# Three-head graph-attention layer: the first head's centring folded into its weights, the norm passes put on chosen steps, the softmax done in one step

## The chip, the cores and the metric

One core of a Trainium2 chip runs the whole program in one launch. The metric is the device time of a launch in microseconds (us); the figure quoted is the median of the runs of one kernel. The engines are named as in the profile: PE (TensorE, matmuls and transposes), PEld (its weight loads), DVE (VectorE), ACT (ScalarE), POOL (GpSimd) and SP (SyncE, which here only issues DMAs). They run side by side and meet at semaphores.

## The reference, cut to what matters

Four graph layers follow each other over 50,000 nodes with 64 features and 50,000 edges sorted by destination. Each ends in `x = layernorm(x + layer(x))`, the last in a form of its own. The change is in the last one, a transformer convolution with three heads, whose outputs go one after the other through a layer norm with `gamma` and `beta`:

```
def _transformer_conv(x, src, dst, edge_attr, Wq, bq, Wk, bk, Wv, bv, We, Wskip, bskip):
    ...
    logits = jnp.sum(q[dst] * ke, axis=-1) / jnp.sqrt(jnp.float32(d))
    m = jax.ops.segment_max(logits, dst, num_segments=n)
    ex = jnp.exp(logits - m[dst])
    den = jax.ops.segment_sum(ex, dst, num_segments=n)
    alpha = ex / den[dst]
    msg = (v[src] + e) * alpha[:, None]
    out = jax.ops.segment_sum(msg, dst, num_segments=n)
    return out + x @ Wskip.T + bskip
...
s = jnp.zeros((X.shape[0], D), X.dtype)
for i in range(K):
    out = _transformer_conv(X, src, dst, edge_attr, Wq[i], ...)
    s = _layer_norm(s + out, gamma[i], beta[i])
return jax.nn.relu(s)
...
x = _layernorm(x + _L3_gnn_ref(x, edge_index, edge_attr_2, ...), axis=-1)
```

So every node gets four norms one after the other: i = 0, 1, 2 for the heads, and i = 3 for the last line, on `x + relu(s)`. Head 0 starts from s = 0, so its norm is taken of `out` alone.

## The kernel before

The function `transformer` does this last layer. The 50,000 nodes are 500 tiles of S = 100 nodes; each tile has a window of K = 128 edge slots. Two tiles are a pair (250 pairs, one for each **step** of the loops), 10 pairs are a **group** of GT = 20 tiles (GP = 10 steps, NG = 25 groups). Each engine runs its own loop over the steps `st`, written out in full, with waits on semaphores and no other tie between the loops. Below, n is the step's number within its group, `st % 10`.

What one step does, engine by engine:

- PE: in even steps `turn_rows` transposes gathered rows (L2093); `spread` multiplies the node rows `xg` by the one-hot `hotT` into `pD` (L2103); at n = 0 `turn_logits` (L2146), at n = 2 `turn_alpha` (L2154); `sums(st - 14)` adds up the weighted messages of the pair 14 steps back into `pO` (L2135, L2136); `products(st)` makes logit products and values in `pY` (L2112); in odd steps `turn_x` (L2124).
- ACT copies PSUM out: `rowsT` (L2185), `xd` (L2191), `o` (L2210), `value` (L2197), `xT` (L2203); it also does `exps` (L2214), the squares of the norms (L2225), and `root`, ln and exp for one over the square root (L2230, L2232), in the order of the program.
- DVE: one-hots at n = 2, 7 (`hotT`, L2283) and n = 3, 8 (`hot`, L2288); `weigh(st - 13)` makes the weighted values `vw` (L2327); `dots(st)` (L2299, L2302) makes the pair's logits from `pY` and `xd`; then the softmax and the norm passes that are due.
- POOL: in even steps the gather of four tiles of rows (a copy, L2048, and four indirect DMAs, L2051), then, where a head's norm is due, `scale_and_add`: times gamma (L2058) and plus the next head (L2061) or beta (L2066).
- SP: `load_rel` fetches rows for `hotT` (L2025), `load_x` the 20 tiles of `xg` for one group (L2030).

The softmax of a group is in two halves: `maxima` (L2307 to L2309) at n = 0 after `dots`, `weights` (L2313 to L2318) at n = 1 after `dots`. `turn_alpha` on PE at n = 2 waits for the result `al`, and `copy_alpha` on ACT (L2220) follows it.

A norm pass i of a group is, in this order: `centre` on DVE (sum L2346, mean L2347, subtraction L2348), `square` on ACT, `variance` on DVE (L2353, L2354), `root` on ACT, `normalise` on DVE (L2360 to L2365), `scale_and_add` on POOL. The function `norm_at` puts the passes at an even pace of four steps. With CHAIN = 24, group g has `centre` and `square` of pass i at step 10g + 24 + 4i, `variance` one step on, `normalise` two on, `scale_and_add` three on. In pass 3 `centre` first adds the residual, `sq = max(cen, 0) + xg` (L2344), and then raises the semaphore `s_res` (L2345).

The node rows `xg` have XG = 4 buffers, one for a group. A buffer is read by `spread` and `turn_x` in its own group and once more by that residual addition. `load_x` of group g writes the buffer that group g - 4 had:

```
def load_x(g):
    if g >= XG:
        sp.wait_ge(s_res, g - XG + 1)
    sp.dma_start(xg[:, g % XG, :, 0:D], tiles(x, g * GT, GT)).then_inc(s_xg[g % XG], 16)
```

and `spread(p)` waits for it with `pe.wait_ge(s_xg[p // GP % XG], 16 * (p // GP // XG + 1))`. Two more waits come up later: `spread(p)` waits for `s_Ds`, the copy of `xd` of the step before, and `sums` waits for `s_vw`, the weighted values.

Of the kernel before, what the change touches and what calls it, by code (L numbers as in the profile page):

```python
# [23 lines left out]
ALU = mybir.AluOpType  # L24
# [6 lines left out]
D = 64  # L31
W = D + 1
H = 3
# [155 lines left out]
def wide(ap, shape):  # L189
    return ap.to_broadcast(shape)  # L190
# [734 lines left out]
S = 100  # L925
# [993 lines left out]
def transformer(k, x, out):  # L1919
# [11 lines left out]
    LB = 14  # L1931
    CHAIN = LB + GP
    Y3 = H * W
    STEPS = PAIRS + LB + 20
    with k.stage() as ctx:
# [22 lines left out]
        wyv = sb(ctx, "wyv", [F3, Y3 + HD])  # L1958
        ws = sb(ctx, "ws", [W, HD])
        late = sb(ctx, "late", [W, H - 1, D])  # L1960
        gamma = sb(ctx, "gamma", [S, H, D])
# [25 lines left out]

        def norm_at(st, first):

            g, n = divmod(st - CHAIN - first, GP)  # L1990
            found = []
            for back in range(2):
                if 0 <= g - back < NG:
                    i, rest = divmod(n + back * GP, 4)
                    if rest == 0 and i < H + 1:
                        found.append((g - back, i))
            return found
        centred = [x_ for st in range(STEPS) for x_ in norm_at(st, 0)]
        summed = [x_ for st in range(STEPS) for x_ in norm_at(st, 1)]
        norms = [x_ for st in range(STEPS) for x_ in norm_at(st, 2) if x_[1] < H]  # L2000
        scaled = [x_ for st in range(STEPS) for x_ in norm_at(st, 3) if x_[1] < H]

# [8 lines left out]
        with nc.Block() as block:  # L2011
# [30 lines left out]
            def _(pool):  # L2042
# [26 lines left out]
                for st in range(STEPS):  # L2069
                    if st % 2 == 0 and st // 2 + RQ < QUADS:  # L2070
                        gather(st // 2 + RQ)
                    for g, i in norm_at(st, 3):
                        if i < H:
                            scale_and_add(g, i)

            @block.tensor
            def _(pe):
                pe.wait_ge(s_w, 16 * len(loads))
                for i in range(H):
                    pe.matmul(pY[0][0:F3, 0, i * W:(i + 1) * W], wk[:, i, :], wq[:, i, :], start=True, stop=True)  # L2080
                    pe.transpose(pY[1][0:F3, 0, i * D:(i + 1) * D], nat[:, i, 0:F3], k.ident[0:D, 0:D])
                    ins = pe.transpose(pO[0:W, i * D:(i + 1) * D], nat[:, i, F3:F3 + W], k.ident[0:D, 0:D])
                ins.then_inc(s_fold, 1)
                pe.wait_ge(s_one, 2)
                pe.wait_ge(s_c, 2)

# [88 lines left out]
            def _(act):  # L2175
# [46 lines left out]
                def square(g, i):  # L2222
                    n = centred.index((g, i)) + 1
                    act.wait_ge(s_cen, n)
                    act.activation(sq[:, g % 2, :, :], cen[:, g % 2, :, :], ACT.Square).then_inc(s_sq, 1)  # L2225

# [11 lines left out]
                for st in range(STEPS):  # L2238
                    p = st - LB
                    if st % 2 == 0 and st // 2 + 1 < QUADS:  # L2240
                        copy_rows(st // 2 + 1)
                    if st < PAIRS:
                        copy_spread(st)
                    g, n = divmod(st, GP)
                    if n == 2 and 1 <= g <= NG:
                        copy_alpha(g - 1)
                    if 0 <= p < PAIRS:
                        copy_out(p)
                    if st < PAIRS:
# [9 lines left out]
                    if (st - CHAIN) % GP == 5 and 0 <= (st - CHAIN - 15) // GP < NG and st >= CHAIN + 15:  # L2259
                        store((st - CHAIN - 15) // GP)  # L2260

            @block.vector
            def _(dve):
                dve.memset(rows[:, :, :, D + 2:F3], 1.0).then_inc(s_one, 1)
                dve.memset(xg[:, :, :, D:W], 1.0).then_inc(s_one, 1)
# [64 lines left out]

                def centre(g, i):
                    b = g % 2
                    if i == 0:
                        dve.wait_ge(s_Os, (g + 1) * GP)
                        if g >= 2:
                            dve.wait_ge(s_out, 16 * (g - 1))
                        cur = o[:, b, :, 0:D]
                    else:
                        cur = sq[:, b, :, :]
                    if 0 < i < H:  # L2340
                        dve.wait_ge(s_next, scaled.index((g, i - 1)) + 1)
                    if i == H:
                        dve.wait_ge(s_next, scaled.index((g, i - 1)) + 1)
# [4 lines left out]
                    dve.tensor_tensor(cen[:, b, :, :], cur, wide(mean[:, b, :].unsqueeze(2), [S, GT, D]), ALU.subtract).then_inc(s_cen, 1)  # L2348

                def variance(g, i):  # L2350
                    b = g % 2
                    dve.wait_ge(s_sq, centred.index((g, i)) + 1)
                    link(dve.tensor_reduce(ssq[:, b, :], sq[:, b, :, :], AX.X, ALU.add))  # L2353
                    dve.tensor_scalar(ssq[:, b, :], ssq[:, b, :], 1.0 / D, EPS, ALU.mult, ALU.add).then_inc(s_var, 1)  # L2354

                def normalise(g, i):
# [5 lines left out]
                    link(dve.tensor_scalar(t, t, -0.5, 1.5, ALU.mult, ALU.add))  # L2362
                    link(dve.tensor_tensor(r, r, t, ALU.mult))
                    done = s_norm if i < H else s_y
                    dve.tensor_tensor(cen[:, b, :, :], cen[:, b, :, :], wide(r.unsqueeze(2), [S, GT, D]), ALU.mult).then_inc(done, 1)  # L2365
                one_hots_T(0)
                for st in range(STEPS):
# [14 lines left out]
                    for c, i in norm_at(st, 0):  # L2382
                        centre(c, i)
                    for c, i in norm_at(st, 1):
# [403 lines left out]
```

## Time and profile before

| what | value |
|---|---|
| median of 3 runs | 5497.77 us (5484.13 to 5499.58) |
| the profiled execution: its time | 5492.27 us |
| its span in the trace | 5486.9 us |
| PE busy | 4573.5 us, 83% |
| DVE busy | 3648.1 us, 66% |
| POOL busy | 3138.4 us, 57% |
| ACT busy | 1463.8 us, 27% |
| mean granted clock of PE | 0.592 of full speed |

The span runs from the first to the last instruction that the trace holds; the time of an execution is 5.4 us more than the span here. The layer of the change runs from about 3440 us to the end. Times in the rows are counted from the start of the span. "Busy" is time inside instructions; of a wait the profile names the engine and line that ended it. A granted clock of 0.5 is 1.2 GHz, 1.0 is 2.4 GHz.

### The profile page before, as it was taken

The numbers are of one execution on the slowest core, as the hardware profiler recorded it, in microseconds if no ns is written. First come the engines' busy times: TensorE is split into PE (matmuls) and PEld (weight loads), VectorE is DVE, ScalarE is ACT, GpSimd is POOL, SyncE is SP. The second block draws the span as 40 slices with busy tenths as digits, with TensorE's granted clock in tenths as the row PEclk, the third lists the DMA queues.
The fourth block names the chain that finished last, engine by engine and source line by source line (L and its number), as shares of the span: only waits on it lengthen the run. The fifth ranks groups of instructions, "written<-read, shape, count | busy, mean of one in ns | idle before, by whom it ended". The sixth has DMA issues, their size and how long they took to land. (4 is left out here: it accounts for less than half of the span.)

```text
span 5486.9 us, 73233 instructions
## 1 busy us (share of the span) xinstructions
PE 4573.5 (83%) x20178; PEld 3653.0 (67%) x20253; DVE 3648.1 (66%) x10281; ACT 1463.8 (27%) x3457; POOL 3138.4 (57%) x2805
## 2 busy tenths in 40 slices
PE   7929999889998899999577777598888888888882
PEld 4518999788887566666476676376666666666662
DVE  8854444477777455555477777347777777777786
ACT  0001111111111344444233333222322223222221
POOL 0017777666665555555377776336655565656643
PEclk9965555555555677788555555555555555555555
DMA  4033444333333333344234433211111111111110
GB/s 99 0 111 79 86 87 88 77 79 79 80 79 70 79 82 83 81 87 87 65 88 94 96 96 78 54 30 36 40 32 34 40 35 39 35 33 38 36 24 12
DMA packets 776393, 348.91 MB, mean 64 GB/s; under 512 B 664079, under 2 KB 723179, under 8 KB 773639
## 3 DMA queue, kind: packets, MB, share of 16 engines
q1 hardware_dynamic: 441027, 197.74, 14.8%
q0 software_dynamic: 82112, 84.18, 7.9%
q10 hardware_dynamic: 253000, 64.01, 5.3%
q8 instruction: 109, 1.79, 0.1%
q14 instruction: 145, 1.19, 0.1%
HBM read 255.81 MB, written 89.86 MB: 63 GB/s over the span
## 5 line engine op out<-in xcount | busy, mean ns | idle before, releaser
L1111 POOL DMA_INDIRECT rows<-scaled,w_src x1000 | 955.1, 955 | 408.7 <-issue 302.0
L1435 POOL DMA_INDIRECT rows<-x,w_src x500 | 475.3, 951 | 401.5 <-DVEq L1562 255.8
L1695 POOL DMA_INDIRECT rows<-x,w_src x500 | 563.3, 1127 | 208.0 <-issue 151.4
L2112 PE MATMUL pY<-wyv,rowsT 67*128 67x387 f32 x1000 | 663.8, 815 | 0.0
L2051 POOL DMA_INDIRECT rows<-x,w_src x500 | 557.7, 1115 | 142.6 <-issue 141.4
L2058 POOL TENSOR_TENSOR cen<-cen,gamma 100x1280 f32<-100x1280 f32 x75 | 253.5, 3380 | 646.1 <-DVE cen L2365 646.0
L2135 PE MATMUL pO<-vw,hot 128*100 128x192 f32 x1000 | 427.6, 529 | 70.0 <-DVE vw L2327 63.5
L1257 PE MATMUL pA<-hot,rows 128*64 128x100 f32 x2000 | 380.8, 376 | 76.4 <-DVE hot L1306 62.4
L2299 DVE TENSOR_TENSOR prod<-pY,xd 128x390 f32<-128x390 f32 x250 | 140.4, 562 | 442.1 <-ACT value L2197 442.1
L2112 PEld LDWEIGHTS pY<-wyv,rowsT 67*128 67x128 f32 x1000 | 315.4, 321 | 151.8 <-issue 138.3
L2136 PE MATMUL pO<-ws,xT 65*100 65x192 f32 x1000 | 406.8, 508 | 0.0
L1257 PEld LDWEIGHTS pA<-hot,rows 128*64 128x64 f32 x2000 | 323.1, 224 | 105.3 <-issue 96.3
L1289 ACT ACTIVATE aT<-pA 64x500 f32<-64x500 f32 x200 | 116.2, 581 | 1013.2 <-PE pA L1257 1013.2
L1270 PE MATMUL pC<-wa,aT 64*100 64x64 f32 x2000 | 382.9, 375 | 0.0
L1266 PE MATMUL pB<-wx,xT 65*100 65x64 f32 x2000 | 361.9, 367 | 0.0
L1270 PEld LDWEIGHTS pC<-wa,aT 64*100 64x100 f32 x2000 | 345.4, 277 | 23.3
L1266 PEld LDWEIGHTS pB<-wx,xT 65*100 65x100 f32 x2000 | 357.0, 287 | 0.5 <-issue 0.5
L2103 PEld LDWEIGHTS pD<-xg,hotT 100*128 100x128 f32 x1000 | 247.3, 321 | 143.8 <-issue 142.5
L1306 DVE TENSOR_SCALAR hot<-iota_s,w_rel,w_weight 128x100 f32<-128x100 f32 x1000 | 273.6, 354 | 97.1 <-DVE y L1321 49.1
L1708 PE MATMUL pE<-er,hotT 100*128 100x1 f32 x1000 | 213.8, 345 | 125.5 <-DVE hotT L1816 125.5
L2135 PEld LDWEIGHTS pO<-vw,hot 128*100 128x100 f32 x1000 | 244.5, 274 | 102.2 <-DVE vw L2327 77.8
L1346 PE MATMUL pF<-busy 128*128 128x512 bf16 x825 | 291.3, 466 | 8.3 <-issue 5.7
(288 smaller groups left out, 9049.6 us busy)
## 6 DMA issues: line engine op xcount, KB each, us to landing
hotT<-rel_rows SPq DMA_DIRECT2D x100, 500.0 KB
stackT<-in_edge_T_dram SPq DMA_DIRECT2D x500, 56.0 KB
rows<-x,w_src POOLq DMA_INDIRECT x1500, 3.2
rows<-scaled,w_src POOLq DMA_INDIRECT x1000
xin<-in_x_dram ACTq DMA_DIRECT2D x100, 125.0 KB
hidden<-y SPq DMA_DIRECT2D x100, 125.0 KB
scaled<-y SPq DMA_DIRECT2D x100, 125.0 KB
xin<-hidden ACTq DMA_DIRECT2D x100, 125.0 KB
```

What stands on the lines that cost most here:

```text
L1111: pool.indirect_dma_start(self.rows[:, h, u, 0:D], None, self.table, bass.IndirectOffsetOnAxis(ap=self.k.w_src[:, t:t + 1].bitcast(U32), a ...
L1257: ins = pe.matmul(pA[h][:, u * S:(u + 1) * S], g.rows[:, h, u, :], hot[:, h, u, :], start=True, stop=True)
L1266: pe.matmul(pB[:, u * D:(u + 1) * D], xT[:, h, u * S:(u + 1) * S], wx[:, :], start=True, stop=True)
L1270: ins = pe.matmul(pC[:, u * D:(u + 1) * D], aT[:, h, u * S:(u + 1) * S], wa[:, :], start=True, stop=True)
L1306: ins = dve.tensor_scalar(hot[:, h, u, :], k.iota_s[:, :], k.w_rel[:, t], k.w_weight[:, t], ALU.is_equal, ALU.mult)
L1346: pe.matmul(bank[:, :], ones[:, 512:512 + K], ones[:, 0:512], start=True, stop=True)
L1435: pool.indirect_dma_start(rows[:, b % RB, u, :], None, x, bass.IndirectOffsetOnAxis(ap=k.w_src[:, t:t + 1].bitcast(U32), axis=0)).then_inc ...
L1695: pool.indirect_dma_start(rows[:, b % RB, u, :], None, x, bass.IndirectOffsetOnAxis(ap=k.w_src[:, t:t + 1].bitcast(U32), axis=0)).then_inc ...
L2051: pool.indirect_dma_start(rows[:, q % RQ, u, 0:D], None, x, bass.IndirectOffsetOnAxis(ap=k.w_src[:, t:t + 1].bitcast(U32), axis=0)).then_i ...
L2112: ins = pe.matmul(pY[p % 2][:, i, 0:Y3 + HD], rowsT[:, t // Q % 2, t % Q, :], wyv[:, :], start=True, stop=True)
L2135: pe.matmul(pO[:, i * HD:(i + 1) * HD], hot[:, p // UP % 2, t % UT, :], vw[:, p % 2, i, :], start=True, stop=False)
L2136: ins = pe.matmul(pO[:, i * HD:(i + 1) * HD], xT[:, t // Q % 2, t % Q, :], ws[:, :], start=False, stop=True)
```

## The change

Four edits, all within `transformer`:

1. A matrix `centring` (the identity minus 1/64) takes the place of the identity where the first head's value and skip weights are transposed. Its output `o[..., 0:64]` then has a mean of zero, and pass 0 needs no `centre`: `square` reads `o` directly, and so does `normalise`. The part of `centre` that waited for the store of an earlier group (`s_out`) moves to `normalise`.
2. `centre` is cut in two, `means` (residual, sum, mean) and `centre` (the subtraction). `norm_at` gives way to a table PIECES of steps counted from CHAIN, and CHAIN becomes 25.
3. The softmax is done in one step: `maxima` at n = 0 ahead of `weigh`, `weights` at n = 0 after `dots`. On ACT `exps` comes ahead of `copy_value`. `turn_alpha` stays at n = 2.
4. On DVE `normalise` comes ahead of `dots` instead of at the end of the step; the store of a group comes four steps later.

The steps n of the passes, before and now (pass 0, 1, 2, 3):

| piece | before | now |
|---|---|---|
| means | 4, 8, 2, 6 | none, 8, 4, 9 |
| centre | 4, 8, 2, 6 | none, 9, 5, 1 |
| square | 4, 8, 2, 6 | 4, 9, 5, 1 |
| variance, root | 5, 9, 3, 7 | 5, 1, 6, 2 |
| normalise | 6, 0, 4, 8 | 6, 2, 7, 3 |
| scale_and_add | 7, 1, 5, none | 6, 2, 7, none |

The residual of group g (pass 3) was at step 10g + 36 and is now at 10g + 39. `load_x`, `load_rel`, the buffers and the loop of PE are as they were.

```diff
-    CHAIN = LB + GP
+    CHAIN = LB + GP + 1
...
-    STEPS = PAIRS + LB + 20
+    STEPS = PAIRS + LB + 24
...
+        PIECES = {"mean": {1: 3, 2: 9, 3: 14}, "centre": {1: 4, 2: 10, 3: 16}, "square": {0: -1, 1: 4, 2: 10, 3: 16},
+                  "variance": {0: 0, 1: 6, 2: 11, 3: 17}, "scale": {0: 1, 1: 7, 2: 12, 3: 18}}
+
+        def due(what, st):
+
+            return [(g, i) for i, at in PIECES[what].items() for g, rest in [divmod(st - CHAIN - at, GP)] if rest == 0 and 0 <= g < NG]
...
+                        pe.matmul(pY[1][0:F3, 0, 0:D], nat[:, 0, 0:F3], centring[:, :], start=True, stop=True)
+                        pe.matmul(pO[0:W, 0:D], nat[:, 0, F3:F3 + W], centring[:, :], start=True, stop=True)
...
+                    if n == 0 and 1 <= g <= NG:
+                        exps(g - 1)
                     if st < PAIRS:
                         copy_value(st)
...
-                    if n == 0 and 1 <= g <= NG:
-                        exps(g - 1)
...
+                dve.tensor_scalar(centring[:, :], k.ident[0:D, 0:D], 1.0 / D, None, ALU.subtract).then_inc(s_c, 1)
...
-                def centre(g, i):
+                def means(g, i):
                     b = g % 2
...
+                    cur = sq[:, b, :, :]
+                    dve.wait_ge(s_next, scaled.index((g, i - 1)) + 1)
                     if i == H:
...
                         link(dve.scalar_tensor_tensor(cur, cen[:, b, :, :], 0.0, xg[:, g % XG, :, 0:D], ALU.max, ALU.add))
                         dve.sem_inc(s_res, 1)
...
-                    if 0 <= p + 1 < PAIRS:
-                        weigh(p + 1)
-                    if st < PAIRS:
-                        dots(st)
                     g, n = divmod(st, GP)
                     if n == 0 and 1 <= g <= NG:
                         maxima(g - 1)
-                    if n == 1 and 1 <= g <= NG:
+                    if 0 <= p + 1 < PAIRS:
+                        weigh(p + 1)
+                    for c, i in due("scale", st):
+                        normalise(c, i)
+                    if st < PAIRS:
+                        dots(st)
+                    if n == 0 and 1 <= g <= NG:
                         weights(g - 1)
-                    for c, i in norm_at(st, 0):
+                    for c, i in due("mean", st):
+                        means(c, i)
+                    for c, i in due("centre", st):
                         centre(c, i)
-                    for c, i in norm_at(st, 1):
+                    for c, i in due("variance", st):
                         variance(c, i)
-                    for c, i in norm_at(st, 2):
-                        normalise(c, i)
```

Two places of DVE's order show how the table moves the work. The first is the residual addition, in a group in the middle of the layer. In the kernel before it stands in step n = 6, behind that step's `dots` (the first two rows) and ahead of the `weigh` and `dots` of n = 7 (the last three):

```order
L2299 TENSOR_TENSOR prod<-pY,xd 128x390
L2302 TENSOR_REDUCE logits<-prod 128x2x3
L2344 SCALAR_TENSOR_TENSOR sq<-cen,xg 100x1280
L2346 TENSOR_REDUCE mean<-sq 100x20
L2347 TENSOR_SCALAR mean<-mean 100x20
L2348 TENSOR_TENSOR cen<-sq,mean 100x1280
L2360 TENSOR_TENSOR tmp<-rstd 100x20
```

In the changed kernel it stands in step n = 9; the rows behind L2351 are those of n = 0 of the next group, the softmax's first half and its second:

```order
L2307 TENSOR_TENSOR prod<-pY,xd 128x390
L2310 TENSOR_REDUCE logits<-prod 128x2x3
L2344 SCALAR_TENSOR_TENSOR sq<-cen,xg 100x1280
L2346 TENSOR_REDUCE mean<-sq 100x20
L2347 TENSOR_SCALAR mean<-mean 100x20
L2351 TENSOR_TENSOR cen<-sq,mean 100x1280
L2315 SCALAR_TENSOR_TENSOR top<-pen,pX 60x128
L2316 SCALAR_TENSOR_TENSOR full<-pen,top 60x128
L2317 TENSOR_TENSOR ex<-pX,full 60x128
L2335 TENSOR_TENSOR vw<-value,alpha 128x192 x2
```

The residual addition has moved three steps towards the next group's first step. The second place is n = 0 itself, DVE in the changed kernel, from `dots` on; `al` (L2326) is what `turn_alpha` at n = 2 waits for, and the last row but two is the `dots` of n = 1:

```order
L2307 TENSOR_TENSOR prod<-pY,xd 128x390
L2310 TENSOR_REDUCE logits<-prod 128x2x3
L2321 SCALAR_TENSOR_TENSOR run<-cont,ex 60x128
L2322 SCALAR_TENSOR_TENSOR full<-pen,run 60x128
L2323 RECIPROCAL top<-full 60x128
L2326 TENSOR_TENSOR al<-ex,top 60x128
L2335 TENSOR_TENSOR vw<-value,alpha 128x192 x2
L2307 TENSOR_TENSOR prod<-pY,xd 128x390
L2310 TENSOR_REDUCE logits<-prod 128x2x3
L2351 TENSOR_TENSOR cen<-sq,mean 100x1280
```

The second half of the softmax was behind the `dots` of n = 1 and is now ahead of it, one `products` of PE earlier.

## Rows read from the trace of the kernel before

**Rows 1.** The page: the span.

```profile
span 5486.9 us, 73233 instructions
```

**Rows 2.** Waits from 3440 us on: who waited for whom, total, times, longest.

```profile
PE pX L2154 <- DVE al L2318: 113.6, 25, 6.1
...
SPq L2030 <- DVEq L2345: 428.9, 21, 21.5
```

**Rows 3.** Timeline, PE's `turn_logits` of five groups: start, duration, what, [idle before].

```profile
3669.00 0.42 PE L2146 MATMUL pX<-ident,logits 128*60 128x128 f32 x1
...
4426.22 0.42 PE L2146 MATMUL pX<-ident,logits 128*60 128x128 f32 x1 [0.33 <-DVE logits L2302]
...
4503.15 0.42 PE L2146 MATMUL pX<-ident,logits 128*60 128x128 f32 x1 [0.33 <-DVE logits L2302]
...
4577.79 0.42 PE L2146 MATMUL pX<-ident,logits 128*60 128x128 f32 x1 [0.33 <-DVE logits L2302]
...
5335.93 0.42 PE L2146 MATMUL pX<-ident,logits 128*60 128x128 f32 x1 [1.94 <-DVE logits L2302]
```

**Rows 4.** Timeline of PE and DVE in one group, from `products` of n = 2.

```profile
4447.75 2.79 PE L2112 MATMUL pY<-wyv,rowsT 67*128 67x387 f32 x4
...
4451.10 0.56 DVE L2299 TENSOR_TENSOR prod<-pY,xd 128x390 f32<-128x390 f32 x1 [5.03 <-ACT value L2197]
...
4453.69 2.79 PE L2112 MATMUL pY<-wyv,rowsT 67*128 67x387 f32 x4
...
4457.80 0.95 PE L2103 MATMUL pD<-xg,hotT 100*128 100x65 f32 x4
...
4461.16 0.85 PE L2112 MATMUL pY<-wyv,rowsT 67*128 67x387 f32 x1
```

**Rows 5.** Timeline of DVE, then PE, at n = 1 and 2 of that group.

```profile
4439.44 1.04 DVE L2313 TENSOR_TENSOR_SCAN run<-cont,ex 60x128 f32<-60x128 f32 x1
...
4444.79 0.36 PE L2154 MATMUL pX<-ident,al 60*128 60x60 f32 x1 [4.71 <-DVE al L2318]
```

**Rows 6.** Groups of DVE instructions by line and form, from 3700 to 5300 us: busy, mean ns | idle.

```profile
L2327 DVE TENSOR_TENSOR vw<-value,alpha 128x192 f32<-128x192 f32 x422 | 131.9, 353 | 0.0
...
L2365 DVE TENSOR_TENSOR cen<-cen,rstd 100x1280 f32<-100x1280 f32 x84 | 125.3, 1492 | 2.9
...
L2299 DVE TENSOR_TENSOR prod<-pY,xd 128x390 f32<-128x390 f32 x212 | 119.0, 561 | 341.9 <-ACT value L2197 341.9
...
L2283 DVE TENSOR_SCALAR hotT<-hotT,part 100x1280 f32<-100x1280 f32 x42 | 36.8, 875 | 0.0
L2348 DVE TENSOR_TENSOR cen<-o,mean 100x1280 f32<-100x1280 f32 x21 | 31.3, 1493 | 0.7
...
L2346 DVE TENSOR_REDUCE mean<-o 100x20 f32<-100x1280 f32 x21 | 31.0, 1476 | 0.0
...
L2363 DVE TENSOR_TENSOR rstd<-rstd,tmp 100x20 f32<-100x20 f32 x84 | 15.1, 180 | 2.9
```

**Rows 7.** Timeline of DVE and SP at n = 6; the DMAs' busy tenths of 4402:4412, 0.25 us each.

```profile
4402.30 1.49 DVE L2344 SCALAR_TENSOR_TENSOR sq<-cen,xg 100x1280 f32<-100x1280 f32 x1 [0.23 <-POOL cen L2066]
...
4403.87 0.30 SPq L2030 DMA_DIRECT2D xg<-x  x1
...
DMA  0000000000023479878977888899300000005000
```

**Rows 8.** Timeline at n = 6 and 7 of a group: ACT, then PE.

```profile
4484.11 1.27 ACT L2225 ACTIVATE sq<-cen 100x1280 f32<-100x1280 f32 x1 [6.22 <-DVE cen L2348]
...
4485.69 1.09 PE L2103 MATMUL pD<-xg,hotT 100*128 100x65 f32 x4 [0.86 <-ACT xd L2191]
```

**Rows 9.** Timeline of DVE: `hot` at n = 3, with POOL gathering, and at n = 8, beside POOL's addition.

```profile
4455.30 1.19 DVE L2288 TENSOR_TENSOR hot<-iota_s,w_rel 128x1000 f32<-128x1000 f32 x1
...
4490.64 3.80 DVE L2288 TENSOR_TENSOR hot<-iota_s,w_rel 128x1000 f32<-128x1000 f32 x1 [0.19 <-PE pO L2136]
```

**Rows 10.** A stretch's busy time on PE, PEld, DVE, ACT, POOL, then PE's granted clock, DMA share, GB/s.

```profile
4397.50:4407.70 10.20, 6.37 (x34) 4.66 (x33) 8.18 (x13) 2.35 (x7) 9.36 (x6) 1.00 0.21 41
...
4426.22:4503.15 76.93, 68.92 (x203) 52.68 (x203) 57.91 (x93) 22.40 (x54) 45.78 (x32) 0.50 0.15 36
```

More of the change, by code:

```diff
@@ L1959, in transformer @@
         ws = sb(ctx, "ws", [W, HD])
+        centring = sb(ctx, "centring", [D, D])
         late = sb(ctx, "late", [W, H - 1, D])
@@ L1986, in transformer @@
         tiles = lambda dram, t, n: dram.rearrange("(j i) d -> i j d", i=S)[:, t:t + n, 0:D]
[L1988 to L2001, printed above, removed]
+        PIECES = {"mean": {1: 3, 2: 9, 3: 14}, "centre": {1: 4, 2: 10, 3: 16}, "square": {0: -1, 1: 4, 2: 10, 3: 16},
+                  "variance": {0: 0, 1: 6, 2: 11, 3: 17}, "scale": {0: 1, 1: 7, 2: 12, 3: 18}}
+        def due(what, st):
+            return [(g, i) for i, at in PIECES[what].items() for g, rest in [divmod(st - CHAIN - at, GP)] if rest == 0 and 0 <= g < NG]
+        centred, squared, summed, normed = ([x_ for st in range(STEPS) for x_ in due(what, st)] for what in ("centre", "square", "variance", "scale"))
+        norms = [x_ for x_ in normed if x_[1] < H]
+        scaled = norms
         def n_x(st):
@@ L2071, in _ @@
                         gather(st // 2 + RQ)
-                    for g, i in norm_at(st, 3):
+                    for g, i in due("scale", st):
                         if i < H:
@@ L2222, in square @@
                 def square(g, i):
-                    n = centred.index((g, i)) + 1
-                    act.wait_ge(s_cen, n)
-                    act.activation(sq[:, g % 2, :, :], cen[:, g % 2, :, :], ACT.Square).then_inc(s_sq, 1)
+                    if i:
+                        act.wait_ge(s_cen, centred.index((g, i)) + 1)
+                        cur = cen[:, g % 2, :, :]
+                    else:
+                        act.wait_ge(s_Os, (g + 1) * GP)
+                        if g >= 2:
+                            act.wait_ge(s_y, g - 1)
+                        cur = o[:, g % 2, :, 0:D]
+                    act.activation(sq[:, g % 2, :, :], cur, ACT.Square).then_inc(s_sq, 1)
                 def root(g, i):
@@ L2252, in _ @@
                         copy_x(n_x(st))
-                    if n == 0 and 1 <= g <= NG:
-                        exps(g - 1)
-                    for c, i in norm_at(st, 0):
+                    for c, i in due("square", st):
                         square(c, i)
-                    for c, i in norm_at(st, 1):
+                    for c, i in due("variance", st):
                         root(c, i)
-                    if (st - CHAIN) % GP == 5 and 0 <= (st - CHAIN - 15) // GP < NG and st >= CHAIN + 15:
-                        store((st - CHAIN - 15) // GP)
+                    if (st - CHAIN) % GP == 9 and 0 <= (st - CHAIN - 19) // GP < NG:
+                        store((st - CHAIN - 19) // GP)
             @block.vector
             def _(dve):
+                dve.tensor_scalar(centring[:, :], k.ident[0:D, 0:D], 1.0 / D, None, ALU.subtract).then_inc(s_c, 1)
                 dve.memset(rows[:, :, :, D + 2:F3], 1.0).then_inc(s_one, 1)
@@ L2363, in normalise @@
                     link(dve.tensor_tensor(r, r, t, ALU.mult))
+                    if i == 0 and g >= 2:
+                        dve.wait_ge(s_out, 16 * (g - 1))
+                    cur = cen[:, b, :, :] if i else o[:, b, :, 0:D]
                     done = s_norm if i < H else s_y
-                    dve.tensor_tensor(cen[:, b, :, :], cen[:, b, :, :], wide(r.unsqueeze(2), [S, GT, D]), ALU.mult).then_inc(done, 1)
+                    dve.tensor_tensor(cen[:, b, :, :], cur, wide(r.unsqueeze(2), [S, GT, D]), ALU.mult).then_inc(done, 1)
                 one_hots_T(0)
```

28 lines of the change are left out of this document (11 added, 17 removed).

## The prediction

> **What bounds the kernel now.** I read the page first, then the waits of the last layer, then the timeline of single groups. The span is 5486.9 us [rows 1]; the profiled execution took 5492.27 us, 5.5 us less than the median of 5497.77 us. The sum is made against the profiled execution and 5.5 us are added at the end. A measurement of this kernel can tell about 0.3% from no change, 16.5 us.
>
> All that changes lies in the last layer, and there the useful clock is PE's `turn_logits`, once a group. From the one at step 30 to the one at step 250, 22 groups take 5335.93 - 3669.00 = 1666.9 us, 75.8 each; single groups take 76.9 or 74.6 [rows 3]. What PE needs by itself: from one `products` to the next 5.94 us after an even step and 7.47 after an odd one [rows 4], so ten steps need 67.1, and with the two softmax transposes (about 0.2 and 0.3 us of PE's time) 67.6. So some 8 us of a group are waiting. The largest wait is that for `al`: 113.6 us in 25 groups, 4.71 in the group shown [rows 2, 5]. The reader should see in rows 5 that DVE begins the second half of the softmax only after the `dots` of n = 1 and needs 5.3 us for it (from 4439.44 until PE starts at 4444.79), while PE has nothing it may do. The rest is shorter: ACT's square waits for DVE's centring and holds back the copy of `xd` behind it (PE 0.86) [rows 8].
>
> **The change, part by part.**
>
> *Softmax in one step.* `weights` now begins after the `dots` of n = 0 and `turn_alpha` stays at n = 2, so a whole `products` interval of 5.9 us lies between. The wait of 4.7 us goes.
>
> *Pass 0 without centring.* In each group DVE loses a sum (1.48), a small instruction (0.2) and a subtraction (1.49) [rows 6], 3.2 us. In the middle of the layer DVE is not the bound, so this is worth nothing by itself; it counts at the end (below). The new matrix is one small instruction before the weights have landed: nothing.
>
> *The residual addition moves from n = 6 to n = 9.* This is the step that I think decides. It is the last reader of an `xg` buffer; `load_x` of group g + 4 waits for it, and SP waited for it in all 21 groups that reuse a buffer [rows 2]. Before, the load was issued at 4403.87, 0.08 us behind the addition's end, and the bytes moved until about 4409.2, 5.3 us later [rows 7]. That was at n = 6, more than three steps before `spread` of the next group's n = 0, so nobody saw it. Now residual of group g stands at step 10g + 39 and the `spread` that needs the load is step 10g + 40. Count from the start of `products` of n = 9:
> - `dots` begins at 3.35 [rows 4], two instructions of 0.56 end at 4.5, the addition of 1.49 runs to 5.9, the load is issued at 6.0.
> - Bytes until 11.3. When the semaphore follows no row shows; the lower bound is 0 more. The upper bound is the `hotT` load, now free to be issued right behind on the same queue with the same 500 KB: if the two share, 5 us more bar the start-up, say 3.7 beyond what I take. I take 0.7, so 12.0, nearest to the one load that the row shows.
> - `spread` of n = 0 would start at 4.1 [rows 4]. PE stands still for 7.9 us.
> A wait of 7.9 us takes the place of one of 4.7.
>
> *What else DVE and ACT do then.* At n = 9 DVE's addition, sum and the next group's centring end at about 9.3, ACT's square at 10.6: hidden in the wait. `products` of n = 0 starts at 12.0 + 3.6 = 15.6, its `dots` at 18.95. Until the `weigh` of n = 3 DVE has three `dots` (3.5), the second half of the softmax (5.3), three `weigh` (1.9, each little under two times 0.353 by overlap), a subtraction (1.5), two variances (3.4), `hotT` (0.9), a `normalise` (2.35) and `hot`. `hot` took 1.19 with POOL gathering and 3.80 beside its arithmetic [rows 6, 9]; at n = 3 POOL will now be busy with the scale of pass 1, released by the `normalise` of n = 2, so I take 3.80. Sum 22.7, end at 41.7. PE would want it at 15.6 + 5.94 + 7.77 + 5.94 + 4.11 + 0.75 = 40.1: a wait of 1.6. From n = 4 to 9 the placing fits: each step's DVE work ends before the `weigh` is wanted, so the waits of before other than that for `al`, 76.9 - 67.6 - 4.7 = 4.6 us a group, go but for this 1.6.
>
> A group at the lower clock is thus 67.6 + 7.9 + 1.6 = 77.1, against 76.9 before.
>
> *The clock.* PE is at 1.2 GHz nearly throughout. Once in about two groups there is a stretch at full clock, as the one from 4397.5 to 4407.7, 29 us before the next `turn_logits` (so near n = 6) and behind the wait for `al` of its group; a group with one is shorter, 74.6 against 76.9 [rows 3, 10]. A wait remains in every group, so I expect such stretches to remain. Where one falls on n = 4 to 6 it is worth up to 4.6 (2.6 to 3 on each of two intervals, less what DVE cannot follow), where it falls on n = 1 to 3, nothing, for DVE sets the pace there. I take 1.6 a group on average, so 75.5, between 0 and 4.
>
> *The ends.* Group 240 to 250 has no load to wait for: 70. Steps 10 to 30 lose the first softmax waits, about 2 us. In the tail the last group's chain loses the 3.2 of its centring and is a little better packed: 5, between 3.2 and 8.
>
> *Sum.* 21 x 75.5 + 70 = 1655.5 against 1666.9: -11.4; ends -7; together -18. 5492.3 - 18 = 5474, and with the 5.5 us 5479 us.
>
> **Rivals.**
>
> *Full clock after every wait.* A wait of 7.9 us is longer than any now, and may be followed by a full-clock stretch in each group, at n = 4 to 6. Against it: after equal waits of 4.7 it came only half the time. 3.8 off each of 21 groups instead of 1.6 makes 73.3: 5433 us.
>
> *The load is not waited for.* If `spread` finds its buffer in time (that I have misread the release or the landing), the square of n = 9 becomes the wait (about 1.0), with 0.5 at n = 2 and 1.6 to 2 at n = 4: 71.0 a group, 5385 us. For it speaks only that no row shows PE waiting on `xg`; the place of the addition speaks against it.
>
> *No full-clock stretches.* The longer standstill may let the clock stay down throughout. All groups then take 77.1: +15, 5513 us. Rows 10 show the full clock following a wait and not the lower one. The Trainium skill, "TensorE: Matmul & The Clock Gate", section "HAM oscillation — how this bites in real kernels", says that repeated waits for a DMA cool the clock each time; by that rule this rival would hold. The trace so far does not agree: its stretches at clock 1.00 come after waits.
>
> *The load lands late (slower).* The `hotT` load used to leave alone, when `spread` of the step before was done. Now SP comes to it right behind `load_x`, on one queue. If the two share the engines the group's rows land at 15.7: 3.7 us more in each of 21 groups, +78 on the forecast's own sum: 5557 us. It decides from a landing about 7.5 us after the issue. Against it, the packets of one queue may well go in order.
>
> **How the numbers follow.** Forecast 0.45; full clock each time 0.18; load not waited for 0.07; no full clock 0.18; late landing 0.12. The forecast lies two us beyond the bound of 16.5, so half of it counts as faster, nearly all the rest as the same; the case without full clock is split between same and slower. Faster 0.47, same 0.28, slower 0.25. The range 5425 to 5535 holds the forecast, full clock each time, no full clock and the milder half of the late landings; about 0.17 is left out. The forecast's own range is 5455 to 5505.
>
> **What would show it.** The wait of PE on `al` gone or under 10 us in all. A new wait of `spread` (L2103), or of PE with no named cause, before `turn_logits`, 7 to 9 us in each of 21 groups, load issued about 6 us after `products` of n = 9. Interval from one `turn_logits` to the next 77 without and 72 to 77 with a full-clock stretch, the last one about 70. POOL no later than now. I am wrong if PE does not stand still ahead of n = 0, if groups are under 72 or above 78.5, or if `al` is still waited for.

## The result and the profile after

The changed kernel took 5455.4 us (median of 7 runs, 5432.3 to 5467.0) against 5490.9 us for the kernel before on the same chip (7 runs, 5467.2 to 5499.6): a ratio of 0.9935, 95% interval 0.991 to 0.996. On a second chip, in the last experiment, it was 0.9987, 0.9954 to 1.0021. So it is faster by something between nothing and 0.9%, far less than the wait for `al` that it takes away. 5479 us had been forecast. The ratios, here and below, leave out single executions that ran over 1.5% above the fastest of their kernel; the medians in us count them.

The span on the page of the changed kernel, against [rows 1]:

```profile
span 5454.1 us, 73309 instructions
```

The span is 32.8 us shorter. `turn_logits` cuts it into parts as in [rows 3]. The timeline of PE in the changed kernel, at steps 30, 240 and 250:

```profile
3623.10 0.30 PE L2147 MATMUL pX<-ident,logits 128*60 128x128 f32 x1 [0.60 <-DVE logits L2310]
...
5239.22 0.42 PE L2147 MATMUL pX<-ident,logits 128*60 128x128 f32 x1
...
5304.34 0.42 PE L2147 MATMUL pX<-ident,logits 128*60 128x128 f32 x1 [1.11 <-DVE logits L2310]
```

The one at step 10 starts at 3544.0, in the kernel before at 3542.7; in the kernel before step 240 is at 5261.4. That gives:

| part | before | after | difference |
|---|---|---|---|
| up to step 10 | 3542.7 | 3544.0 | +1.3 |
| steps 10 to 30 | 126.3 | 79.1 | -47.2 |
| steps 30 to 240, 21 groups | 1592.4 (75.8 each) | 1616.1 (77.0 each) | +23.7 |
| steps 240 to 250 | 74.6 | 65.1 | -9.5 |
| from step 250 to the end | 151.0 | 149.7 | -1.3 |

So the steady part, where all of the change was to act, is slower. What was gained came from steps 10 to 30, which have no norm passes but the first group's beginning. The table sets one execution against one, and the largest difference in it is not firm: the kernel before with a fifth buffer, which does the same work in the same time (ratio 1.0009, below), took 106.8 us for steps 10 to 30 in its profile, not 126.3.

In the steady part the new wait is where it was forecast. The waits of the changed kernel from 3600 to 5240 us, columns as in [rows 2]:

```profile
PE pD L2104 <- issue: 165.8, 21, 8.5
...
PE pO L2136 <- DVE vw L2335: 91.9, 24, 6.2
...
PE pD L2104 <- ACT xd L2192: 21.0, 11, 2.4
```

PE no longer waits for `al`. It waits 21 times, once at each reuse of an `xg` buffer, 165.8 us in all, 7.9 on the mean, ahead of `spread` (L2104), with "issue" for a cause since the profile does not name the transfer. The timeline at the end of one group shows the transfer (the answer to [rows 7]):

```profile
4151.51 1.48 DVE L2344 SCALAR_TENSOR_TENSOR sq<-cen,xg 100x1280 f32<-100x1280 f32 x1
4153.07 0.30 SPq L2026 DMA_DIRECT2D xg<-x  x1
...
4153.42 2.57 SPq L2021 DMA_DIRECT2D hotT<-rel_rows  x1
...
4159.50 1.08 PE L2104 MATMUL pD<-xg,hotT 100*128 100x65 f32 x4 [8.11 <-issue]
```

The residual addition ends at 4152.99, SP issues the load at 4153.07, and PE, idle since 4151.39, goes on at 4159.50, 6.43 us after the issue. The `hotT` load does follow right behind. Over the 21 groups PE goes on 5.7 to 6.8 us after the issue; the bytes alone had moved until 5.3 us after it in [rows 7], without a load behind, so the second load costs the first little, if anything.

The intervals from one `products` to the next, the median over groups 4 to 23, worked out from the starts in the timeline (n is the step that the interval begins with; under "sum" the ten together). The experiments are below:

| kernel | 0 | 1 | 2 | 3 | 4 | 5 | 6 | 7 | 8 | 9 | sum |
|---|---|---|---|---|---|---|---|---|---|---|---|
| before | 5.95 | 12.73 | 5.95 | 7.47 | 5.95 | 7.47 | 5.95 | 9.87 | 7.37 | 8.24 | 76.9 |
| after | 5.94 | 7.95 | 5.95 | 7.47 | 5.95 | 7.47 | 5.95 | 7.47 | 8.91 | 15.84 | 78.9 |
| after, 5 buffers | 7.77 | 7.95 | 5.95 | 7.47 | 5.95 | 7.47 | 5.95 | 7.47 | 8.91 | 6.76 | 71.6 |
| before, softmax in one step | 5.95 | 7.95 | 5.95 | 7.47 | 5.95 | 7.47 | 5.95 | 9.88 | 7.37 | 8.23 | 72.2 |
| after, residual at n = 8 | 5.94 | 7.95 | 5.95 | 7.47 | 5.95 | 7.47 | 5.95 | 7.47 | 9.32 | 11.28 | 74.8 |
| 5 buffers, one weigh | 4.31 | 9.15 | 5.95 | 7.47 | 5.95 | 7.47 | 5.95 | 7.47 | 5.95 | 7.22 | 66.9 |

Read the second line against the first: 4.8 us gone at n = 1, the 3.8 of waiting at n = 7 and 8 together become 3.0, all at n = 8, and 7.6 are added at n = 9. Intervals under 5.94 or 7.47 have full-clock stretches in them.

### The profile page after: what moved, and what is told of

Its sections match the earlier page's. It is cut to its first block and busy times, and to the rows that moved or that the text cites. A ratio compares the mean times of both kernels' runs of the same rounds, so it can differ in the third digit from the quotient of the medians.

```text
span 5454.1 us, 73309 instructions
## 1 busy us (share of the span) xinstructions
PE 4479.9 (82%) x20255; PEld 3584.6 (66%) x20255; DVE 3676.8 (67%) x10207; ACT 1486.0 (27%) x3457; POOL 3075.4 (56%) x2805
## 5 line engine op out<-in xcount | busy, mean ns | idle before, releaser
L1435 POOL DMA_INDIRECT rows<-x,w_src x500 | 475.3, 951 | 402.9 <-DVEq L1562 257.1
L1695 POOL DMA_INDIRECT rows<-x,w_src x500 | 561.2, 1122 | 211.6 <-issue 152.1
L2113 PE MATMUL pY<-wyv,rowsT 67*128 67x387 f32 x1000 | 625.4, 773 | 0.0
L2054 POOL TENSOR_TENSOR cen<-cen,gamma 100x1280 f32<-100x1280 f32 x75 | 217.0, 2894 | 711.0 <-DVE cen L2371 711.0
L2047 POOL DMA_INDIRECT rows<-x,w_src x500 | 530.5, 1061 | 140.8 <-issue 140.3
L2136 PE MATMUL pO<-vw,hot 128*100 128x192 f32 x1000 | 408.7, 508 | 116.4 <-DVE vw L2335 104.1
L2104 PEld LDWEIGHTS pD<-xg,hotT 100*128 100x128 f32 x1000 | 234.4, 306 | 265.4 <-issue 257.2
L2113 PEld LDWEIGHTS pY<-wyv,rowsT 67*128 67x128 f32 x1000 | 298.0, 304 | 141.1 <-issue 120.4
L2137 PE MATMUL pO<-ws,xT 65*100 65x192 f32 x1000 | 388.7, 488 | 0.0
L2104 PE MATMUL pD<-xg,hotT 100*128 100x65 f32 x1000 | 224.5, 372 | 189.1 <-issue 165.8
L1346 PE MATMUL pF<-busy 128*128 128x512 bf16 x900 | 315.0, 469 | 0.0
```

The lines of the kernel that those rows point to most:

```text
L1346: pe.matmul(bank[:, :], ones[:, 512:512 + K], ones[:, 0:512], start=True, stop=True)
L1435: pool.indirect_dma_start(rows[:, b % RB, u, :], None, x, bass.IndirectOffsetOnAxis(ap=k.w_src[:, t:t + 1].bitcast(U32), axis=0)).then_inc ...
L1695: pool.indirect_dma_start(rows[:, b % RB, u, :], None, x, bass.IndirectOffsetOnAxis(ap=k.w_src[:, t:t + 1].bitcast(U32), axis=0)).then_inc ...
L2047: pool.indirect_dma_start(rows[:, q % RQ, u, 0:D], None, x, bass.IndirectOffsetOnAxis(ap=k.w_src[:, t:t + 1].bitcast(U32), axis=0)).then_i ...
L2104: ins = pe.matmul(pD[:, i * W:(i + 1) * W], hotT[:, p // UP % 2, t % UT * K:(t % UT + 1) * K], xg[:, p // GP % XG, t % GT, :], start=True, ...
L2113: ins = pe.matmul(pY[p % 2][:, i, 0:Y3 + HD], rowsT[:, t // Q % 2, t % Q, :], wyv[:, :], start=True, stop=True)
```

## The experiments

All times of a chip stand beside runs of the kernel before on that chip, whose median was 5457 to 5472 us on the later chips.

**Five buffers for the node rows.**

```diff
-    RQ, VP, XG = 3, 16, 4
+    RQ, VP, XG = 3, 16, 5
```

with a fifth semaphore. Applied to the changed kernel:

> The changed kernel with five buffers for the node rows instead of four, so that a group's load no longer waits for the residual addition of the group just finished. Load theory: the standstill of PE of 8 us ahead of turn_logits in 21 groups goes, the square of n = 9 leaves about 1 us of it; a group at the lower clock falls from 78.7 to 71 or 72, 21 x 7 = 147 us off: 5455 - 147 = 5308 us. Clock theory on top: with the long wait gone PE runs with small gaps only, and the stretches at 2.4 GHz become longer, as at steps 14 to 30 of the changed kernel; then groups fall below 70 and the time below 5280. Rival, the standstill has another cause (the copy of xd, held back by the square of n = 9): no change, 5455 within 16.

5326.4 us, ratio 0.9756 (0.9701 to 0.9811). The timeline of PE at the end of a group reads:

```profile
4157.14 2.79 PE L2113 MATMUL pY<-wyv,rowsT 67*128 67x387 f32 x4
4161.24 0.96 PE L2104 MATMUL pD<-xg,hotT 100*128 100x65 f32 x4
```

and the longest wait of `spread` in its steady part:

```profile
PE pD L2104 <- ACT xd L2192: 68.6, 21, 3.6
```

`spread` starts 4.10 us after `products` of n = 9, as in [rows 4], and no wait is left there. A group falls from 77.0 to 71.3 us on average. In place of the load come two smaller waits: for ACT's copy of `xd`, 21 times, 3.3 us each, which delay PE by 1.8 us at n = 0 (7.77 for 5.94; n = 9, at 6.76, has part of a full-clock stretch in it), and the old one for `vw` at n = 8 (8.91, as with four buffers). So the load is shown as the cause of the standstill. The full-clock stretches did not get longer, as the second theory wanted: in steps 30 to 240 those behind the early one lasted 3.4 to 6.8 us, and the time stayed above 5280.

Applied to the kernel before:

> Control: the kernel before with five buffers for the node rows. Load theory: its load lands three steps early, so nothing changes: 5491 within 16. Rival, the fourth buffer held it up too: over 16 us faster.

5467.1 against 5459.9 us, ratio 1.0009 (0.9973 to 1.0045): nothing, as the load theory wants. With four buffers and the residual at n = 6 nobody waits. (In the first list of DVE's order ahead of the prediction, the last three rows still belong to n = 6.)

**One part of the change alone: the softmax in one step,** put into the kernel before (`maxima` ahead of `weigh` and `weights` after `dots`, both at n = 0; `exps` ahead of `copy_value`):

> The kernel before with the softmax in one step and nothing else of the change. If the wait for al is what bound it: 4.7 us off each of 24 groups, less what other waits take over, 60 to 110 us, and if the early stretch at 2.4 GHz comes from the missing wait of the first two softmaxes, another 40: 5341 to 5431. Rival, DVE is the bound and the work only moves: no change, 5491 within 16.

5367.7 us, ratio 0.9799 (0.9722 to 0.9876). This one part is worth more than the whole change. In the table its n = 1 falls from 12.73 to 7.95 and all the rest stays.

**The change without it:** `weights` at n = 1 again.

```diff
-                    if n == 0 and 1 <= g <= NG:
+                    if n == 1 and 1 <= g <= NG:
                         weights(g - 1)
```

> The changed kernel with the second half of the softmax back at n = 1. If the early stretch at 2.4 GHz (81.9 us long) needs the first softmaxes to be early, steps 10 to 30 take 126 us again instead of 79, and a wait for al of 2 to 5 us comes back in each group: 5455 + 47 + 21 x 2 to 4 = 5544 to 5586. Rival, the early stretch is a matter of chance or of another part: only the waits come back, 5497 to 5540, or, if DVE has room enough, 5455.

5532.3 us, ratio 1.0122 (1.0066 to 1.0177). From 3600 to 5300 us PE waits for `al` 22 times, 35.8 us in all, 1.6 each: less than the 4.71 of [rows 5], since the softmax's second half got cheaper by itself (below). It is not all that comes back: in the profile steps 10 to 30 took 119.2 us and not 79.1, and the median interval at n = 8 rose from 8.91 to 11.08. The placing of the passes, the fold and the earlier `maxima` and `exps` thus make the kernel 1.2% slower without the early second half.

**The fold alone,** put into the kernel before:

> The kernel before with the first head's centring in the weights and nothing else of the change: DVE loses 3.2 us a group at n = 4, where it is not late. Nothing in the groups (75.5 to 75.9), 3 to 5 us in the tail: the same within 16. Rival, DVE is the bound all along: 3.2 x 22 = 70 us faster.

5436.3 us, ratio 0.9942 (0.9904 to 0.998). More than expected. In the profiled execution the end from step 250 on is 5.7 us shorter (145.3 for 151.0), as the chain of the last group says. The rest is in the groups, 75.0 for 75.8: most take 75.2 or 76.7, nearly as before (74.4, 75.4 or 76.9), but four of them took 70.2, each with a full-clock stretch of 17.1 us that no group of the kernel before had. Why such a stretch begins when it does no run here shows.

**The early stretch.** In the changed kernel PE had the full clock for 81.9 us within steps 14 to 33. Whether that hangs on the first softmaxes was tried by making only those of the first two groups late again:

```diff
-                    if n == 0 and 1 <= g <= NG:
+                    if n == (1 if g <= 2 else 0) and 1 <= g <= NG:
                         weights(g - 1)
```

> The changed kernel with the second half of the softmax at n = 1 in the first two groups alone (steps 11 and 21). If the early stretch at 2.4 GHz needs PE to run without a wait there, steps 10 to 30 take 107 to 126 us instead of 79, and the whole 28 to 47 us more, 5480 to 5505 on the chip where the changed kernel took 5455. If the stretch is chance or has another cause: 79 to 86 us there and only 2 to 5 us more. Groups from step 30 on stay at 77.

5503.0 us, ratio 1.0054 (1.0019 to 1.009). Steps 30 to 240 took 77.1 a group, as without the edit; steps 10 to 30 took 119.2. The stretch from step 10 to 30, columns as in [rows 10], of the changed kernel and of this one:

```profile
3544.00:3623.10 79.10, 74.53 (x369) 58.31 (x369) 53.77 (x106) 32.00 (x81) 46.01 (x47) 0.89 0.26 54
```

```profile
3563.70:3683.00 119.30, 113.07 (x369) 86.53 (x369) 53.95 (x106) 34.50 (x81) 45.05 (x47) 0.57 0.16 36
```

The same 369 matmul records, the same work on DVE, at a mean clock of 0.89 and of 0.57. PE was idle for 4.6 us in the one and 6.2 in the other (stretch less busy time), so 1.7 of the 40.2 us are waiting and the rest is the clock. Against the changed kernel's two ratios, 0.9935 and 0.9987, this one's 1.0054 is 0.7 to 1.2% more, 37 to 65 us. But the early stretch is not certain to come where nothing waits. Profiled executions of kernels with the one-step softmax took 79, 80, 79, 85, 86, 97, 97 and once 125 us for steps 10 to 30; those with the late one took 126, 107, 107, 119 and 119. The execution with 125 is that of "pass 1 centred at n = 0" below. Its stretch:

```profile
3556.70:3681.40 124.70, 124.66 (x369) 95.09 (x370) 50.95 (x105) 35.65 (x82) 49.72 (x53) 0.50 0.16 36
```

PE worked without a gap and still had 1.2 GHz throughout. The kernel before shows the same for half as long: busy for all of 62 us from 3553 to 3615 us, at a clock of 0.50.

When the long stretch begins stays open, then; where it ends the profiles do show. In all 13 of them the first full-clock stretch behind step 10 fell back in, or within 2 us behind, the first wait of PE of over 1.5 us that fell into it. In the changed kernel that is a wait for `vw` near step 33, until 3644.75, with the fall at 3643.8; the shorter stretches of its steady part end in such waits too, and over all 13 profiles each of the 230 stretches from step 10 on fell in, or within 6 us behind, a wait of PE of over 1.3 us. The timeline of PE in the changed kernel, at that place and in one group, where the clock was full from 4189.9 to 4200.1 and from 4210.4 to 4217.2:

```profile
3644.75 0.96 PE L2136 MATMUL pO<-vw,hot 128*100 128x192 f32 x2 [5.11 <-DVE vw L2335]
...
4201.03 1.08 PE L2104 MATMUL pD<-xg,hotT 100*128 100x65 f32 x4 [2.36 <-ACT xd L2192]
...
4219.20 0.96 PE L2136 MATMUL pO<-vw,hot 128*100 128x192 f32 x2 [6.13 <-DVE vw L2335]
```

Once PE runs at the full clock, DVE and ACT no longer keep up, PE waits, and with the wait the clock falls. With a late softmax such a wait comes early. In two kernels that have it (the kernel before with five buffers, and with the fold alone) the stretch began 21 us after step 10, as early as in the changed kernel (18), and fell after 30.7 us in a wait of 3.1 us for `al` at step 22; both took 107 us for steps 10 to 30. In the other three with a late softmax it began only 90 to 104 us after step 10. Whether the waits for `al` before that held it back is not shown; the one at step 12 (2.24 us) stands in all five profiles, the one at step 22 (1.6 us) in these three alone.

**The hot matrix out of the way.** In the five-buffer kernel:

```diff
-                    if st % UP == 3 and ...:
-                        one_hots((st - LB + 1) // UP + 1)
                     if n == 0 and 1 <= g <= NG:
                         maxima(g - 1)
...
                         weights(g - 1)
+                    if st % UP == 3 and ...:
+                        one_hots((st - LB + 1) // UP + 1)
```

> Five buffers, and the one-hot of steps n = 3 and 8 made after dots instead of ahead of weigh. In the five-buffer kernel PE still waits about 2.9 us for vw at n = 8 (interval 8.9 instead of 5.95), where hot (2.7) and one weighing (3.3 instead of 0.35) stand beside POOL's scale of pass 2. If hot ahead of weigh is what makes vw late: the interval at n = 8 falls to 6 to 7, 2 us x 21 = 42 off, about 5285. If it is the weighing's own wait for a POOL instruction that is running: nothing or under 1 us a group, 5305 to 5326.

5325.9 us, ratio 0.9723 (0.9646 to 0.98), against 0.9756 without: the intervals overlap. The interval at n = 8 fell from 8.91 to 8.25. So the place of `hot` was a small part of it.

**Pass 1 centred at n = 0,** in addition:

```diff
-"centre": {1: 4, ...}, "square": {0: -1, 1: 4, ...}
+"centre": {1: 5, ...}, "square": {0: -1, 1: 5, ...}
```

> As e5, and centre and square of pass 1 moved from n = 9 to n = 0. In the five-buffer kernel the interval at n = 0 is 7.77 instead of 5.94, put down to the square of n = 9 that holds ACT's copy of xd. If so 1.8 us a group go, 38 in all beyond e5. Rival: DVE is then late at n = 0 and 1 and the wait turns up at n = 1 or 2: no gain over e5.

5268.0 us, ratio 0.9606 (0.9527 to 0.9685), against 0.9723 for the step before it; the intervals just overlap. In its profiled execution (5326.8 us) the median interval at n = 0 is 4.19 for 7.90 and that at n = 1 9.09 for 7.95. More went at n = 0 than the 1.8 expected, because a full-clock stretch of 10.2 us now lies there in every group, and some of it came back at n = 1; a group is 68.3 for 71.6.

**One instruction for the two weighings,** in addition:

```diff
-                    for i in range(2):
-                        ins = dve.tensor_tensor(vw[:, p % 2, i, :]..., wide(alpha[:, g % 2, :, t + i].unsqueeze(2), [K, H, D]), ALU.mult)
+                    ins = dve.tensor_tensor(vw[:, p % 2, :, :]..., wide(alpha[:, g % 2, :, t:t + 2]..., [K, 2, H, D]), ALU.mult)
```

> As e6, with the two weighings of a step in one instruction, so that POOL can come between them no more. At the lower clock the interval at n = 8 is 7.8 in e6; if the second weighing's wait for POOL is what is left of it, it falls to 6 to 6.5, 1.5 us x 21 = 30 us off, about 5240. If the first one's wait counts: no change from 5268. At 97% busy at 1.2 GHz PE leaves no more than 1 or 2 us a group.

5228.5 us (5221 to 5244), ratio 0.9588 (0.9531 to 0.9645): 4.1% under the kernel before. The ratio does not tell it from the step before (0.9606), but the interval at n = 8 does: it fell from 7.79 to 5.95, nothing above what PE needs. In the step before the first weighing there took 2.20 us, until POOL's multiplication was done, and the second 3.04, until its addition was done; the single one takes 2.39, waits for one POOL instruction instead of two, and PE has the result in time. Its steady part, columns as in [rows 10]:

```profile
3633.00:5002.60 1369.60, 1289.43 (x4243) 1001.91 (x4244) 1174.61 (x1650) 485.66 (x1130) 920.07 (x652) 0.58 0.19 42
```

65.2 us a group with PE busy 94% of it, against 83% in the changed kernel (1340.46 of 1616.10).

**The dose of the load wait.** Four buffers, and only the residual and mean of pass 3 a step earlier:

```diff
-PIECES = {"mean": {1: 3, 2: 9, 3: 14}, ...
+PIECES = {"mean": {1: 3, 2: 9, 3: 13}, ...
```

> The changed kernel, four buffers, with the residual addition and mean of pass 3 one step earlier, at n = 8. Load theory: the load is issued about 3 us later than a whole step earlier, since mean of pass 1 stands ahead of it and POOL has just finished pass 2; PE's wait ahead of turn_logits falls from 8.1 to 2.5 to 4.5, a group at the lower clock from 78.7 to 73 to 75, in all 75 to 120 us less than the changed kernel, 5335 to 5380. Rival, DVE at n = 8 is too full and vw comes late at n = 9: under 40 us less.

5358.2 us, ratio 0.9817 (0.9738 to 0.9896). The interval at n = 9 falls from 15.84 to 11.28, PE's wait from 7.9 to 3.4 on the mean, and n = 8 rises by 0.4; a group at the lower clock is 74.3. One number in a table is worth some 95 us (5454 to 5358 on one chip). The wait follows the place of the addition, which shows its cause a second time.

**The changed kernel again, on that chip:**

> The changed kernel itself on this chip, to stand beside the others. 5455 as before within 20; groups from step 30 on 77; steps 10 to 30 between 79 and 120 us, by when the early stretch at 2.4 GHz begins in the execution that is profiled.

5454.0 against 5457.3 us, ratio 0.9987 (0.9954 to 1.0021). Groups from step 30 on 77.1; steps 10 to 30 79.7, with the early stretch of 81.9 us again. The kernel before was itself 34 us faster on this chip than on the first (5457 against 5491), which is as much as the change gains on the first.

## Why the prediction was right, and where not

The time held, at the lower end of the forecast's own range (5455 to 5505), and the mechanism that decides was named: the freed wait for `al` comes back as a wait for the node rows. That the sum of it all came out so near is in good part luck, as the last step shows. The steps, one by one:

- *The wait for `al` goes.* It did, all of it. The half of the softmax that was to take 5.3 us took less: the scans had been slow because of what stood beside them. `full` of the second half, in the kernel before and then in the changed one, there with the row of the weighings, from the groups of DVE instructions (columns as in [rows 6]):

```profile
L2314 DVE TENSOR_TENSOR_SCAN full<-pen,run 60x128 f32<-60x128 f32 x21 | 61.3, 2919 | 0.7
```

```profile
L2335 DVE TENSOR_TENSOR vw<-value,alpha 128x192 f32<-128x192 f32 x390 | 225.9, 619 | 1.8 <-PE pO L2137 0.3 <-issue 0.2
...
L2322 DVE TENSOR_TENSOR_SCAN full<-pen,run 60x128 f32<-60x128 f32 x20 | 8.3, 417 | 0.7
```

  With `run` (1.04 us before, 0.41 now) 0.8 us for both where it was 4.0. At n = 1 POOL ran its scale beside them, at n = 0 it does not.
- *The load wait: 7.9 us forecast, 7.9 measured* on the mean (7.3 to 8.5). The landing was taken at 6.0 us after the issue; PE went on after 5.7 to 6.8, 6.43 in the row above. Right, and right on the late landing too: it did not come.
- *A wait of 1.6 us at n = 4 and none at n = 8.* This step failed, in the place and not in kind. `hot` at n = 3 took 1.2 us and not 3.8: it started together with POOL's addition, and it was the addition that took longer (3.95 us for 2.88). The first weighing behind it took 3.04, but `vw` was in time, so PE did not wait there. The contention fell on n = 8, with POOL doing two passes one behind the other (n = 6 and 7). The timeline of the changed kernel there:

```profile
4137.19 2.89 POOL L2054 TENSOR_TENSOR cen<-cen,gamma 100x1280 f32<-100x1280 f32 x1 [3.56 <-DVE cen L2371]
...
4138.44 2.70 DVE L2296 TENSOR_TENSOR hot<-iota_s,w_rel 128x1000 f32<-128x1000 f32 x1 [0.26 <-PE pO L2137]
4140.15 3.72 POOL L2062 TENSOR_TENSOR cen<-cen,beta 100x1280 f32<-100x1280 f32 x1
...
4141.06 3.30 DVE L2335 TENSOR_TENSOR vw<-value,alpha 128x192 f32<-128x192 f32 x2
...
4144.41 0.96 PE L2136 MATMUL pO<-vw,hot 128*100 128x192 f32 x2 [2.69 <-DVE vw L2335]
```

  Two weighings of together 0.6 us take 3.30: the first lasts until POOL's addition is done at 4143.87, the second has its usual 0.35. From 3700 to 5200 us the mean of one weighing was 619 ns (first row of the fence before), where it had been 353 [rows 6]. So it is not `hot` alone that slows beside POOL's arithmetic, and I had applied that to the one instruction for which a row showed it. 2.96 us at n = 8 for the 1.6 at n = 4: that is most of the miss of 1.8 in a group (78.9 for 77.1). The rest is 0.3 at n = 9 and 0.2 at n = 1, where `turn_alpha` costs PE 0.48 and not 0.3. With it one of the prediction's own signs of being wrong came up, groups above 78.5: 10 of the 21, the longest 79.3.
- *The clock: 1.6 us a group.* Measured 78.9 - 77.0 = 1.9. It came in 8 of the 21 groups, as stretches of 10.2 and 6.8 us, and a ninth has the end of the early stretch. Behind nine of the 21 waits for the node rows the full clock came 29 us after `turn_logits`, behind the other 12 not before the next such wait: neither after every wait nor after none, so both rivals on it failed. The reading behind the forecast, a full-clock stretch "behind the wait", was half of it: each of the 16 stretches behind those waits within the steady part ended in a wait, of 2.3 or 6.2 us, that the faster PE ran into. The rule of the Trainium skill named with the rival ("TensorE: Matmul & The Clock Gate", "HAM oscillation — how this bites in real kernels") fits that falling, though these were waits for ACT and DVE and not for a DMA. On the 8 us waits for the load it had nothing to act on: the clock was already at 1.2 GHz ahead of all 21 of them.
- *The ends: -12 forecast, -57 measured* (up to step 30 -2 forecast and -46 measured, the last group -5 and -9.5, the tail -5 and -1.3). This is the step that failed in size. Steps 10 to 30 were priced by the waits in them, 2 us, and the clock was not asked. The two errors, +31 in the steady part (+23.7 for -6.9) and -45 in the ends, had opposite signs; that the time came out within 0.5% is the luck of their cancelling as well as the mechanism. The steady part, which the mechanism is about, was forecast to gain and lost.

As to the 47 us: the run with only the first two softmaxes late is 37 to 65 us slower than the changed kernel, so the early softmaxes are worth about that, and in the profiles nearly all of it (all but 1.7 of 40.2 us) comes by way of the clock. The Trainium skill says in "TensorE: Matmul & The Clock Gate", section "What's actually happening", that activity releases the throttle. The rows at 0.89 and 0.57 agree. The row with PE at 124.66 busy of 124.70 us and a clock of 0.50 does not, nor do the 62 us of the kernel before, so activity by itself did not do. When the early stretch begins stays open; it began between 3531 and 3597 us in seven profiled executions with the one-step softmax, and in one only behind step 30.

For the contention, the Trainium skill, "SBUF — State Buffer", section "Who interferes with whom", says that DVE and POOL share a port pair with an exclusive lock, held for a whole instruction by whichever issues first, and that a `tensor_tensor` with both inputs in SBUF contends with POOL's reads while `tensor_reduce` never does. The trace agrees: 3.30 us for the two weighings, while the variance's sum (L2353 before, L2356 after) took 1.48 wherever it stood. The scans above behave in the same way, 2.92 us against 0.42.

Not every overlap slows DVE: in the kernel before 98 weighings began 0.04 to 0.9 us behind the recorded start of a multiplication or addition on POOL and all took 0.35, and POOL's took 3.1 to 4.0 us for 2.88. The rows fit that whichever of the two is under way holds the other; what decides it where both begin within a few tenths of a microsecond they do not show. And it is not only instructions with two SBUF inputs: `hotT` (L2291, one such input and a factor for each partition) took 3.52 us for 0.88 in 12 of 40 cases, beside POOL's addition.

## What to carry to other kernels

When a table moves work, list for each moved instruction not only who waits for its result but whose buffer it is the last to read, and how far ahead of the reuse it now stands: here one step of distance for a transfer of 6 us cost 8 us a group, and a fifth buffer gave it back, one smaller number in the table more than half of it. Try the parts of a change apart: the one-step softmax alone was worth 2%, the placing around it lost most of that. Place DVE's operations on SBUF that PE waits for away from POOL's arithmetic, those that read two SBUF tensors first. And count a PE wait that falls into a stretch at the full clock twice: beside its own length, the clock fell in it or soon behind it.

## What had not been expected of the hardware

- A short weighing of 0.35 us on DVE took 3.04 beside one POOL instruction; putting two weighings in one instruction took 1.8 us a group off at n = 8 (7.8 to 5.95).
- DVE's scans over 60 x 128 take 0.41 us alone and 1.04 to 2.92 us beside POOL's arithmetic.
- PE's clock rose for up to 81.9 us in a row where PE had no wait over 1.5 us, and 1.7 us more of waiting in that part went with 40 us more of time; yet one execution stayed at 1.2 GHz through 125 us of uninterrupted work.
- Every one of the 18 full-clock stretches of the changed kernel from step 10 on fell back while PE stood in a wait, of 2.3 to 6.2 us, for `xd` or `vw`.
- The same program on the same chip differed by 65 us from run to run (5424 to 5489 us), with mean clocks of 0.607 and 0.595. The work is the same, so most of this is likely the clock; it does not follow run for run (with the fifth buffer 5420 us at 0.603 and 5444 at 0.606).
